# Token scatters issued in another order with a wait each, and the output stage of a mixture-of-experts layer rearranged

## The chip, the cores and the metric

One core of a Trainium2 chip. The metric is the device time of one execution in microseconds (us). Five engines with queues of their own work side by side: TensorE (PE), VectorE (DVE), ScalarE (ACT), GpSimd (POOL) and SyncE (SP), which issues DMAs. ACT and POOL issue DMAs too. Each engine executes its instructions in the order of the program and waits for the others by semaphores.

## The reference

A transformer layer in float32: attention with RMS-normed, rotated q and k, a layer norm, then a mixture of experts (8 experts, top 2, one shared expert) and a second layer norm. 4096 tokens (8 batches of 512), width 256, hidden width 1024. In short:

```python
x = _layernorm(x + attention(x))                       # per batch of 512 tokens
normed = x * rsqrt(mean(x * x) + 1e-8) * norm_weight
shared = maximum(normed @ sw1 + sb1, 0) @ sw2 + sb2     # every token
scores, idx = top_k(sigmoid(normed @ router_w.T), 2)
w = scores / (sum(scores) + 1e-6)
h = maximum(einsum('td,edh->teh', normed, ew1) + eb1, 0)
eo = einsum('teh,eho->teo', h, ew2) + eb2
out = _layernorm(x + shared + (eo of the two chosen experts, weighted by w))
```

## The kernel before

**Front (0 to about 500 us).** Attention for batches c = 0 to 7 runs as a software pipeline. Every engine walks the same counter g from -33 to 209 (`step(g)`), and the work of batch c with offset `off` is done at g = 20 c + off (`due`). So one batch takes 20 positions, and the work of several batches with different offsets is interleaved on each engine. An engine passes from one position to the next as soon as its own waits allow.

Of batch c the rows are normed on POOL at offsets 35 and 39 (`norms`, first instruction L578, and `shifted`, L603); DVE makes the experts' input rows in `xnh` (`normalised`, L1046) and computes each token's two slots in the experts' lists (`ranked`, L1089, `sl_i`). POOL then writes each row to its slots in DRAM (`scatter(c, t, k)`, L590: t is one of 4 tiles of 128 tokens, k is 0 or 1, the first or second expert). A scatter writes the row's tag for k into `xnh` with a memset (L597), then issues one indirect DMA (L599). The tag of k = 1 overwrites that of k = 0 in the same buffer, so it has to wait until the DMA of k = 0 has read it. Before, the four k = 0 are issued at offsets 58, 59, 61, 63 with no wait for each other, and the four k = 1 at 64, 66, 67, 68, all of them after all four k = 0 have landed (`landed`). For the last batch (c = 7) all four k = 1 are at offset 63.

Between the scatters POOL has work for later batches in its queue. In terms of g modulo 20 its order is: 13 and 17 `swap`; 15 and 19 `norms`; 1 `nat_high`, `swap`; 3 `nat_twice`, `nat_high`; 5 `nat_twice`, `swap`; 9 `nat_high`; 11 `nat_twice`, `nat_high`; 13 `nat_twice`. `swap` (L549, L552) is half of the rotation of q and k: DVE adds it in `summed` (L979) one position later. `nat_high` (L561) and `nat_twice` (L568, L569) make float16 copies of q and k; between the two DVE has `nat_low` (L1004), and PE transposes the result. From g = 161 tiles of the shared expert (6 early ones, `early_hidden`, `early_output`, with a bias add on POOL at L629) are interleaved.

**Routed tiles (about 500 to 950 us).** After the last scatter has landed, SP loads the first rows of the experts' lists, and PE turns them (`turn_rows`, L1433). 39 tiles of 256 rows go through two matmul stages: `hidden` (48 matmuls, L1557) and `output` (48, L1573). PE's order is hidden(i+1), output(i). ACT takes hidden's result (8 Relu, L873, 2 casts, L878), DVE forms the low halves (`split_hidden`, L1220), and output waits for these.

**Output stage (the last 100 us).** Tiles 39 to 48 are the last 10 tiles of the shared expert, worked on by PE in the same order. In these steps the 16 output blocks of 256 tokens (jobs n = 0 to 15) are finished: job 0 in step 39, two jobs in each of steps 40 to 44 and in step 48, one in the others. For a job DVE adds the two weighted rows (`add_routed`, L1257) and measures mean and variance (`measured`, L1275 to L1282), POOL makes root and shift (`root`, L666, L668), ACT scales (`finish`, L902) and issues the store (L906). `started` (L1242) adds tile i's output to the residual for a job of the next step and frees the PSUM bank. The last job instead takes tile 48's output by `finish_add` (L1268). At step i the order before is: ACT hidden(i+1), then finish of all jobs of step i-1; DVE split_hidden(i+1), then the jobs of step i, then started(i). SP loads the blocks of job n as soon as job n-6 has been added (`load_rest`, `load_routed`).

Of the kernel before, what the change touches and what calls it, by code (L numbers as in the profile page):

```python
# [16 lines left out]
P = 128  # L17
NB, T, D = 8, 512, 256
NH, HD = 16, 16
NT = T // P  # L20
# [16 lines left out]
TT = 256  # L37
REGION = NTOK + TT
TOPK = 2
N_SHARED = NTOK // TT  # L40
N_EARLY = 6
N_LATE = N_SHARED - N_EARLY
N_ROUTED = (TOPK * NTOK) // TT + NE - 1
N_TILES = N_ROUTED + N_LATE
# [26 lines left out]
NPOS = 20  # L71
# [15 lines left out]
WEIGH = (54,)  # L87
RANK = (56,)
SCATTER = (58, 59, 61, 63)
SCATTER_2 = (64, 66, 67, 68)  # L90
STORE = (39, 43)
STORE_XT = (43, 49)
SPLIT_X = (-33,)
# [6 lines left out]
EARLY_AT = (161, 164, 166, 168, 170, 172, 176, 178, 178, 180, 182, 185, 188, 192,  # L100
            197, 198, 199, 200, 201, 202, 203, 204, 205, 206)
G_FIRST, G_LAST = -33, 209


def tag_position(c, t, k):

    if k == 0:
        return NPOS * c + SCATTER[t]
    return NPOS * c + (SCATTER_2[t] if c < NB - 1 else SCATTER[-1])


TAGGED = sorted(((c, t, k) for c in range(NB) for t in range(len(SCATTER)) for k in range(TOPK)),
                key=lambda job: (tag_position(*job), job[0], job[2], job[1]))


def due(offsets, g):

    return [((g - off) // NPOS, i) for i, off in enumerate(offsets)
            if (g - off) % NPOS == 0 and 0 <= (g - off) // NPOS < NB]
# [24 lines left out]
DEEP = 6  # L144
# [7 lines left out]
def jobs_of(i):  # L152

    k = i - N_ROUTED
    lo = sum(len(step.split()) for step in SPREAD[:k])
    return range(lo, lo + len(SPREAD[k].split()))


def job_of(i):

    return [t for _, t in JOBS].index(i)
# [30 lines left out]
def program(nc, a, S, keep):  # L192
# [86 lines left out]
    with ExitStack() as ctx:  # L279
# [38 lines left out]
        ob = [final(1).rearrange("p (j d) -> p j d", j=2) for _ in range(DEEP)]  # L318
# [26 lines left out]
        with nc.Block() as block:  # L345
            @block.sync
            def _(sp):
# [128 lines left out]
                def load_rest(n):  # L476

                    if n >= DEEP:
                        sp.wait_ge(S("routed_added"), n - DEEP + 1)
                    sp.dma_start(res[n % DEEP], rest(JOBS[n][0])).then_inc(S(f"res_in{n % DEEP}"), 16)  # L480

                def load_routed(n):

                    s = JOBS[n][0]
                    if n >= DEEP:
                        sp.wait_ge(S("routed_added"), n - DEEP + 1)
                    for k in range(TOPK):
                        row = 1 + k * NTOK + s * TT
                        sp.dma_start(yk[n % DEEP][:, k], a["y_tok"][row:row + TT, :].rearrange("(j p) d -> p j d", p=P)
                                     ).then_inc(S(f"y_in{n % DEEP}"), 16)  # L490

                for u in range(2):
                    sp.wait_ge(S(f"pre_stored{u}"), 16 * (N_LATE // 2))
                sp.wait_ge(S("y_done"), N_EARLY + N_ROUTED)
# [3 lines left out]
                    sp.wait_ge(S(f"y_scattered{par}"), 32 * ((N_ROUTED + 1 - par) // 2))  # L498
                for n in range(DEEP):
                    load_routed(n)  # L500
                for n in range(DEEP, N_SHARED):
                    load_rest(n)
                    load_routed(n)
                for n in range(DEEP):
                    sp.wait_ge(S(f"out_stored{n}"), 16 * len(range(n, N_SHARED, DEEP)))

# [1 line left out]
            def _(pool):  # L508
# [81 lines left out]
                def scatter(c, t, k):  # L590

                    if k == 0:
                        pool.wait_ge(S("slots_ready"), c + 1)
                    landed = 2 * NT * (c // 2) + NT * k
                    if landed:
                        pool.wait_ge(S(f"scattered{c % 2}"), 16 * landed)
                    pool.memset(xnh[:, c % 2, t, 2 * D:2 * D + 1], float(P * (k * NTILE + NT * c + t))).then_inc(S("tagged"), 1)  # L597
                    pool.wait_ge(S("tagged"), TAGGED.index((c, t, k)) + 5)
                    pool.indirect_dma_start(  # L599
                        a["xg_rows"], bass.IndirectOffsetOnAxis(ap=sl_i[:, c % 2, t, k:k + 1], axis=0),  # L600
                        xnh[:, c % 2, t, :], None).then_inc(S(f"scattered{c % 2}"), 16)
# [9 lines left out]
                def step(g):  # L611
                    for c, t in due(QN, g - 3):
                        nat_twice(4 * c + t)
                    for c, t in due(QN, g - 1):
                        nat_high(4 * c + t)
                    for c, t in due(ROPE, g):
                        swap(4 * c + t)
                    for c, u in due(NORMS, g):
                        norms(c, u)
                        shifted(c, u)  # L620
                    for c, t, k in TAGGED:
                        if tag_position(c, t, k) == g:
                            scatter(c, t, k)
                    for kind, m, q in early_due(g - 1):
                        if kind == "H" and q == 1:
                            if m == 0:
                                pool.wait_ge(S("b2s_in"), 16)
                            pool.wait_ge(S(f"e_res_in{m % 2}"), 16 * (m // 2 + 1))
                            pool.tensor_tensor(rs[:, m % 2], rs[:, m % 2], b2s[:].unsqueeze(1).broadcast_to([P, 2, D]),  # L629
                                               ALU.add).then_inc(S("e_biased"), 1)  # L630
# [61 lines left out]
            def _(act):  # L692
# [202 lines left out]
                def finish(n):  # L895

                    slot = n % DEEP
                    act.wait_ge(S("f_shift"), n + 1)
                    if n >= DEEP:
                        act.wait_ge(S(f"out_stored{slot}"), 16 * (n // DEEP))  # L900
                    for j in range(2):
                        act.activation(ob[slot][:, j, :], acc[slot][:, j, :], ACT.Identity, bias=shift[:, slot, j:j + 1],  # L902
                                       scale=rstd[:, slot, j:j + 1]).then_inc(S("out_ready"), 1)
                    s = JOBS[n][0]
                    act.wait_ge(S("out_ready"), 2 * n + 2)
                    act.dma_start(a["out"][s * TT:(s + 1) * TT, :].rearrange("(j p) d -> p j d", p=P), ob[slot]  # L906
                                  ).then_inc(S(f"out_stored{slot}"), 16)

                for i in range(N_ROUTED, N_TILES):
                    if i + 1 < N_TILES:  # L910
                        hidden((i + 1) // 2, (i + 1) % 2, True)
                    if i > N_ROUTED:
                        for n in jobs_of(i - 1):
                            finish(n)
                for n in jobs_of(N_TILES - 1):
                    finish(n)

            @block.vector
            def _(dve):
# [373 lines left out]
                for i in range(N_ROUTED, N_TILES):  # L1293
                    if i + 1 < N_TILES:
                        split_hidden((i + 1) // 2, (i + 1) % 2)
                    last = job_of(N_TILES - 1)
                    for n in jobs_of(i):
                        add_routed(n, acc if JOBS[n][1] is not None and n != last else res)
                        if n == last:
                            finish_add(n)  # L1300
                        measured(n)
                    if i < N_TILES - 1:
                        started(job_of(i))

            @block.tensor
            def _(pe):
# [351 lines left out]
```

## Time and profile before

| | us |
|---|---|
| median of 3 runs | 1052.2 |
| lowest to highest | 1046.2 to 1053.57 |
| the profiled execution, whole time | 1053.57 |
| its span on the core | 1051.8 |
| PE busy | 957.1 |
| ACT busy | 634.9 |
| DVE busy | 609.0 |
| POOL busy | 434.9 |

The profile is of one execution. A row of the timeline gives the start, the duration, the engine, the line in the kernel, what it writes and reads, how many instructions are merged, and in brackets how long the engine had been idle and who released it. Times are us from the start of the span.

### The profile page before, as it was taken

To read this page: it belongs to the slowest core of one execution; us is meant where nothing else is said; L and a number is where in the kernel's file an instruction comes from. 1 tells how busy PE (TensorE), PEld (TensorE's weight loads), DVE (VectorE), ACT (ScalarE), POOL (GpSimd) and SP (SyncE) were. 2 spreads that over 40 slices of the span, in tenths; PEclk is the share of its full clock that TensorE was granted. 3 is DMA by queue.
4 is the path that set the end of the run, shared out by engine and by line. 5 is a ranking of instruction groups with operands and counts; after the bars stand their busy time and mean duration, and the time that the engine had idled before them with its cause. 6 is when DMAs were issued, how large, how long until landed. Compare 5 with 4: busy or idle time off the path is not lost.

```text
span 1051.8 us, 26857 instructions
## 1 busy us (share of the span) xinstructions
PE 957.1 (91%) x9244; PEld 730.2 (69%) x9245; DVE 609.0 (58%) x1162; ACT 634.9 (60%) x1023; POOL 434.9 (41%) x644
## 2 busy tenths in 40 slices
PE   4689998989888888799899999999999999999995
PEld 1344554545444445678788989989998998988884
DVE  7876999798979765664234333343333333336974
ACT  4498997878777785444345454554545445455763
POOL 4564566767666664365022132222323223221311
PEclk9999998999889899999999999999999999999998
DMA  6443443534434456566872122121221212119831
GB/s 199 148 159 115 151 148 136 177 130 167 142 122 142 161 190 211 171 226 230 316 253 68 48 71 71 46 73 44 70 71 50 72 41 71 52 52 309 260 110 40
DMA packets 75386, 139.70 MB, mean 133 GB/s; under 512 B 8304, under 2 KB 45424, under 8 KB 75184
## 3 DMA queue, kind: packets, MB, share of 16 engines
q1 hardware_dynamic: 53248, 98.29, 27.7%
q10 hardware_dynamic: 15248, 21.54, 6.9%
q0 software_dynamic: 6816, 18.88, 4.9%
q8 instruction: 46, 0.75, 0.3%
q14 instruction: 28, 0.23, 0.1%
HBM read 80.11 MB, written 58.58 MB: 132 GB/s over the span
## 4 chain that ended last, share of the span: by engine, by line
PE 62%; POOL 11%; DVE 11%; issue 6%; ACT 6%; DMA 3%; ACTq 0%; SPq 0%; POOLq 0%; DVEq 0%
PE hb L1557 24%; PE yb L1573 23%; PE pv_bank L1351 4%; DMA xg_rows<-xnh,sl_i 3%; ACT prob L722 2%; POOL xg_rows L599 2%; PE ma L1360 2%; PE tr L1433 2%; POOL nat L561 2%; PE slot L1329 1%; PE slot L1338 1%; POOL rsum L549 1%; POOL nat L568 1%; PE yb L1450 1%; POOL nat L569 1%
## 5 line engine op out<-in xcount | busy, mean ns | idle before, releaser
L873 ACT ACTIVATE hf<-hb,b 128x256 f32<-128x256 f32 x392 | 161.2, 468 | 253.0 <-PE hb L1557 250.2
L1220 DVE TENSOR_TENSOR hh<-hf,hh 128x1024 f16<-128x1024 f32 x98 | 126.3, 1292 | 184.3 <-ACT hh L878 184.2
L1557 PE MATMUL hb<-xgT,wts 128*128 128x256 f16 x1872 | 210.8, 273 | 0.4 <-ACT hf L873 0.4
L1573 PE MATMUL yb<-wts,hh 128*128 x1872 | 210.7, 273 | 0.0
L653 POOL DMA_INDIRECT y_tok<-yb,dest x78 | 76.2, 977 | 310.0 <-DVE yb L1231 289.2
L1573 PEld LDWEIGHTS yb<-wts,hh 128*128 128x128 f16 x1872 | 183.1, 98 | 21.2
L1557 PEld LDWEIGHTS hb<-xgT,wts 128*128 x1872 | 181.6, 98 | 20.9 <-issue 0.6
L722 ACT ACTIVATE prob<-slot 128x1024 f32<-128x1024 f32 x160 | 162.5, 1044 | 35.8 <-PE slot L1338 35.7
L878 ACT ACTIVATE hh<-hf 128x1024 f16<-128x1024 f32 x98 | 103.6, 1057 | 3.1
L1360 PE MATMUL ma<-wqkv,xTh 128*128 128x512 f16 (+1 forms) x384 | 85.0, 372 | 15.3 <-DVE xTh L940 9.9
L1329 PE MATMUL slot<-stk 64*128 64x128 f16 (+3 forms) x512 | 65.0, 313 | 34.2 <-ACT prob L722 13.5
L1231 DVE SCALAR_TENSOR_TENSOR yb<-yb,b2bc 128x512 f32<-128x512 f32 x39 | 27.0, 691 | 108.5 <-PE yb L1573 106.8
L1351 PE MATMUL pv_bank<-prob,vst 128*32 128x512 f32 (+3 forms) x1024 | 82.2, 465 | 1.1 <-ACT prob L722 1.1
L599 POOL DMA_INDIRECT xg_rows<-xnh,sl_i x64 | 74.2, 1159 | 17.9 <-POOL xnh L597 17.7
L1360 PEld LDWEIGHTS ma<-wqkv,xTh 128*128 128x128 f16 x384 | 39.0, 106 | 43.6 <-issue 30.3
L1351 PEld LDWEIGHTS pv_bank<-prob,vst 128*32 128x32 f32 x1024 | 31.3, 115 | 51.3 <-issue 44.6
L1329 PEld LDWEIGHTS slot<-stk 64*128 64x128 f16 x512 | 17.5, 95 | 65.7 <-issue 36.2
L1338 PE MATMUL slot<-mask_b,ident_b 128*128 128x256 bf16 (+1 forms) x320 | 57.7, 263 | 0.0
L1557 PE MATMUL hb<-xgT,wts_s 128*128 128x256 f16 x480 | 54.0, 273 | 0.0
L1573 PE MATMUL yb<-wts_s,hh 128*128 128x256 f16 x480 | 53.9, 273 | 0.0
L1557 PEld LDWEIGHTS hb<-xgT,wts_s 128*128 128x128 f16 x480 | 47.0, 98 | 5.4
L1573 PEld LDWEIGHTS yb<-wts_s,hh 128*128 128x128 f16 x480 | 47.0, 98 | 5.4
(174 smaller groups left out, 1432.1 us busy)
## 6 DMA issues: line engine op xcount, KB each, us to landing
stage<-in_w_all SPq DMA_DIRECT2D x36, 512.0 KB, 4.8
w_split<-chunk_hl SPq DMA_DIRECT2D x36, 512.0 KB, 2.9
wts<-w_split SPq DMA_DIRECT2D x8, 2048.0 KB
xg<-xg_rows ACTq DMA_DIRECT2D x37, 264.0 KB, 2.7
wts<-y_tok SPq DMA_DIRECT2D x32, 256.0 KB, 5.2
xTf<-in_xT SPq DMA_DIRECT2D x8, 512.0 KB, 3.8
xin<-in_x SPq DMA_DIRECT2D x8, 512.0 KB, 5.3
resid<-y SPq DMA_DIRECT2D x16, 256.0 KB, 4.1
```

The costliest lines, as they stand in the source:

```text
L599: pool.indirect_dma_start(a["xg_rows"], bass.IndirectOffsetOnAxis(ap=sl_i[:, c % 2, t, k:k + 1], axis=0), xnh[:, c % 2, t, :], None).then_ ...
L653: pool.indirect_dma_start(a["y_tok"], bass.IndirectOffsetOnAxis(ap=dest[:, slot, j:j + 1], axis=0), yb[:, par, j, :], None).then_inc(S(f"y ...
L722: act.activation(dst, src, ACT.Exp, scale=ATT_SCALE).then_inc(S("exp_done"), 1)
L873: act.activation(hf[:, c, :], hb[c // 2][:, (c % 2) * TT:(c % 2) * TT + TT], ACT.Relu, bias=bias, scale=1.0 / WS).then_inc(S("relu_done"), 1)
L878: act.activation(hh[:, par, 0, cs, :], hf[:, cs, :], ACT.Copy).then_inc(S("h_hi"), 1)
L1220: dve.tensor_tensor(hh[:, par, 1, cs, :], hf[:, cs, :], hh[:, par, 0, cs, :], ALU.subtract).then_inc(S("h_lo"), 1)
L1329: pe.matmul(slot[:, 512 * x + col:512 * x + col + T - P * j], stk[rows, par, 1, pr, P * j:P * j + P], stk[rows, par, 0, pr, P * j:T], star ...
L1338: last = pe.matmul(out, ident_b[:], mask_b[:, 0:diag[0], :], start=False, stop=True, skip_group_check=True)
L1351: last = pe.matmul(pv_bank[32 * r:32 * r + 32, P * j:T], vst[:, c % 2, j, 4 * g + r, :], prob[:, g % 2, r, SEG[j]:SEG[j] + T - P * j], sta ...
L1360: last = pe.matmul(out, xTh[:, c % 2, x, k, P * t:P * t + P], wqkv[:, y, k, cols], start=(n == 0), stop=(n == len(pieces) - 1))
L1557: last = pe.matmul(hb[hc // 2][:, (hc % 2) * TT:(hc % 2) * TT + TT], weights(e, c, w, hc * P, P), xgT[:, par, x * DC + c, :], start=(n == ...
L1573: last = pe.matmul(ybank[par][:, j * D:(j + 1) * D], hh[:, par, x, hc, P * j:P * j + P], weights(e, DC + hc * D // CH, w, hc * D % CH, D), ...
```

## The change

**Scatters.** `SCATTER_2` and `tag_position` are gone. Of each tile t, k = 0 is issued at 58, 59, 61, 63 and k = 1 one position later; where both fall on one position, k = 1 of the tile before comes first. Each scatter now waits until every earlier scatter of batches of its parity has landed (`before`), instead of one wait for the four k = 0.

**Output stage.** The store of a job goes from ACT's queue to SP's, which loads for job n + 6 only after it has issued the store of job n. On ACT, step i finishes job n - 1 for each job n of step i, thus in steps 40 to 44 the first job of the same step. On DVE started(i) comes before the jobs of step i, not after.

```diff
-SCATTER_2 = (64, 66, 67, 68)
-def tag_position(c, t, k):
-    if k == 0:
-        return NPOS * c + SCATTER[t]
-    return NPOS * c + (SCATTER_2[t] if c < NB - 1 else SCATTER[-1])
-TAGGED = sorted(((c, t, k) for c in range(NB) for t in range(len(SCATTER)) for k in range(TOPK)),
-                key=lambda job: (tag_position(*job), job[0], job[2], job[1]))
+TAGGED = [(c, t, k) for c in range(NB) for t in range(len(SCATTER)) for k in range(TOPK)]
+TAGGED.sort(key=lambda job: (NPOS * job[0] + SCATTER[job[1]] + job[2], -job[2]))
...
+                def store(n):
+
+                    s = JOBS[n][0]
+                    sp.wait_ge(S("out_ready"), 2 * n + 2)
+                    sp.dma_start(a["out"][s * TT:(s + 1) * TT, :].rearrange("(j p) d -> p j d", p=P), ob[n % DEEP]
+                                 ).then_inc(S(f"out_stored{n % DEEP}"), 16)
...
-                for n in range(DEEP, N_SHARED):
-                    load_rest(n)
-                    load_routed(n)
+                for n in range(N_SHARED):
+                    store(n)
+                    if n + DEEP < N_SHARED:
+                        load_rest(n + DEEP)
+                        load_routed(n + DEEP)
...
-                    landed = 2 * NT * (c // 2) + NT * k
-                    if landed:
-                        pool.wait_ge(S(f"scattered{c % 2}"), 16 * landed)
+                    before = 2 * NT * (c // 2) + 2 * t + k
+                    if before:
+                        pool.wait_ge(S(f"scattered{c % 2}"), 16 * before)
...
-                    for c, t, k in TAGGED:
-                        if tag_position(c, t, k) == g:
-                            scatter(c, t, k)
+                    for c, t in due(SCATTER, g - 1):
+                        scatter(c, t, 1)
+                    for c, t in due(SCATTER, g):
+                        scatter(c, t, 0)
...
-                    s = JOBS[n][0]
-                    act.wait_ge(S("out_ready"), 2 * n + 2)
-                    act.dma_start(a["out"][s * TT:(s + 1) * TT, :].rearrange("(j p) d -> p j d", p=P), ob[slot]
-                                  ).then_inc(S(f"out_stored{slot}"), 16)
...
-                    if i > N_ROUTED:
-                        for n in jobs_of(i - 1):
-                            finish(n)
-                for n in jobs_of(N_TILES - 1):
-                    finish(n)
+                    for n in jobs_of(i):
+                        if n >= 1:
+                            finish(n - 1)
+                finish(N_SHARED - 1)
...
+                    if i < N_TILES - 1:
+                        started(job_of(i))
                     for n in jobs_of(i):
                         add_routed(n, acc if JOBS[n][1] is not None and n != last else res)
                         if n == last:
                             finish_add(n)
                         measured(n)
-                    if i < N_TILES - 1:
-                        started(job_of(i))
```

## Rows read from the trace of the kernel before

**Rows 1.** the page: the span, PE, and engines in the chain that ended last

```profile
span 1051.8 us, 26857 instructions
PE 957.1 (91%) x9244; PEld 730.2 (69%) x9245; DVE 609.0 (58%) x1162; ACT 634.9 (60%) x1023; POOL 434.9 (41%) x644
...
PE 62%; POOL 11%; DVE 11%; issue 6%; ACT 6%; DMA 3%; ACTq 0%; SPq 0%; POOLq 0%; DVEq 0%
```

**Rows 2.** busy time by stretch: start, end, length, engines, clock, DMA

```profile
225.00:274.00 49.00, 43.66 (x456) 24.41 (x456) 44.64 (x95) 39.27 (x55) 33.13 (x53) 0.93 0.46 159
...
960.00:1052.00 92.00, 79.41 (x728) 70.93 (x725) 69.18 (x181) 53.63 (x102) 20.66 (x32) 0.95 0.51 163
```

**Rows 3.** POOL's timeline around the scatters of batch 1

```profile
234.46 1.32 POOL L599 DMA_INDIRECT xg_rows<-xnh,sl_i  x1 [0.29 <-POOL xnh L597]
...
238.42 1.13 POOL L599 DMA_INDIRECT xg_rows<-xnh,sl_i  x1 [0.28 <-POOL xnh L597]
...
241.61 1.09 POOL L599 DMA_INDIRECT xg_rows<-xnh,sl_i  x1 [0.28 <-POOL xnh L597]
...
244.22 0.10 POOL L597 MEMSET xnh<- 128x1 f16 x1 [1.51 <-DMA xg_rows<-xnh,sl_i]
...
244.60 1.30 POOL L599 DMA_INDIRECT xg_rows<-xnh,sl_i  x1 [0.28 <-POOL xnh L597]
...
248.38 0.09 POOL L597 MEMSET xnh<- 128x1 f16 x1
```

**Rows 4.** DVE's timeline, same place

```profile
248.53 0.69 DVE L979 TENSOR_TENSOR rsum<-rot,rsum 128x512 f32<-128x512 f32 x1 [1.66 <-POOL rsum L552]
```

**Rows 5.** L599 at 170 to 360 us, issue to landing

```profile
DMA to landing us min/median/max: 2.4/2.8/6.1
```

**Rows 6.** L599 at 370 to 500 us, issue to landing

```profile
DMA to landing us min/median/max: 2.4/3.2/6.6
```

**Rows 7.** POOL's timeline, batches 4, 6 and 7

```profile
383.02 1.31 POOL L599 DMA_INDIRECT xg_rows<-xnh,sl_i  x1 [0.29 <-POOL xnh L597]
...
403.19 0.72 POOL L578 TENSOR_TENSOR vv<-vv,keep_mhalf 128x2 f32<-128x2 f32 x1 [6.59 <-DVE vv L1041]
...
459.29 1.31 POOL L599 DMA_INDIRECT xg_rows<-xnh,sl_i  x1 [0.29 <-POOL xnh L597]
...
495.43 0.96 POOL L599 DMA_INDIRECT xg_rows<-xnh,sl_i  x1 [0.28 <-POOL xnh L597]
```

**Rows 8.** PE's timeline where the routed tiles begin

```profile
501.78 0.62 PE L1433 MATMUL tr<-keep_ident,xg 128*128 128x128 f16 x8 [3.02 <-DMA xg<-xg_rows]
```

**Rows 9.** timeline of the output stage, parts of one step

```profile
960.54 0.68 DVE L1242 SCALAR_TENSOR_TENSOR wts<-yb,wts 128x512 f32<-128x512 f32 x1
...
962.44 1.09 ACT L902 ACTIVATE wts<-wts,shift_f,rstd_f 128x256 f32<-128x256 f32 x2 [4.91 <-POOL shift_f L668]
...
964.09 1.57 ACT L873 ACTIVATE hf<-hb,b 128x256 f32<-128x256 f32 x4 [0.55 <-ACT wts L902]
...
968.24 1.06 ACT L878 ACTIVATE hh<-hf 128x1024 f16<-128x1024 f32 x1
...
1020.45 1.23 DVE L1220 TENSOR_TENSOR hh<-hf,hh 128x1024 f16<-128x1024 f32 x1 [1.40 <-ACT hh L878]
...
1021.59 1.79 DVE L1257 SCALAR_TENSOR_TENSOR wts<-wts,keep_weights 128x256 f32<-128x256 f32 x4
...
1024.72 0.16 DVE L1282 TENSOR_SCALAR var_eps<-mean_var 128x2 f32<-128x2 f32 x1
...
1025.73 0.20 POOL L668 TENSOR_TENSOR shift_f<-rstd_f,mean_neg_f 128x2 f32<-128x2 f32 x1
```

**Rows 10.** timeline of the output stage, its end

```profile
1028.77 10.64 PE L1573 MATMUL yb<-wts_s,hh 128*128 128x256 f16 x96
...
1035.27 0.69 DVE L1242 SCALAR_TENSOR_TENSOR wts<-yb,wts 128x512 f32<-128x512 f32 x1
...
1041.24 0.69 DVE L1268 SCALAR_TENSOR_TENSOR wts<-yb,wts 128x512 f32<-128x512 f32 x1 [0.15 <-DVE wts L1257]
```

## The prediction

> **What bounds the kernel now.** Start with the page: busy times, then the chain that ended last [rows 1]. PE leads, but POOL and DVE hold a tenth of the chain each. Then read the same by stretch [rows 2], since the share is an average over stages. In one batch period of the front (225 to 274 us, the span of 20 positions) DVE is busy for 44.64 of 49 us and PE for 43.66, ACT and POOL less. So no engine is free, and what moves one of them moves the ring. In the output stage PE is the bound: its two last outputs run as 96 matmuls without a gap [rows 10], 5.3 us for 48, and a step is hidden plus output, some 10.5 us.
>
> Where does POOL bind in the front? In its timeline around the scatters of batch 1 [rows 3] it is busy at every row from 234.46 on, and its one wait is of 1.51 us (ahead of 244.22) for the four k = 0 to land. Behind the scatters in its queue stands `swap`, which ends when the memset of 248.38 begins, and DVE's add of it starts at 248.53 after 1.66 us of idleness whose releaser is that swap [rows 4]. POOL is thus late here, and DVE waits for it now. That is the spot that the change meets.
>
> **Scatters, batches 0 to 3.** The work is the same: eight memsets, eight DMAs. New is a wait ahead of each for the one before to land, in place of one wait for four. The price of a link comes from rows 3: issue at 241.61, landed at about 244.17, memset 244.22, next issue 244.60, so 0.43 us go by between landing and the next issue. From issue to landing it is 2.4 us at the least, 2.8 in the median, 6.1 at the most at 170 to 360 us [rows 5]. I take the median, a link of 3.2 us. The issue itself keeps POOL for some 1.15 us, and the rest of the link POOL stands, unless its queue holds other work: 2.64 us at position 1 modulo 20 (from 235.78, the end of the issue at 234.46, to 238.42), 2.06 at position 3 (239.55 to 241.61), 2.48 at position 5 (245.90 to 248.38, where the memset follows).
>
> After the norms of position 19 the queue now holds k = 1 of tile 0 and k = 0 of tile 1, then at 0 k = 1 of tile 1, at 1 work and k = 0 of tile 2, at 2 k = 1, at 3 work and k = 0 of tile 3, at 4 k = 1, and at 5 work. Issues, with the start of rows 3 at 234.46: 237.7 and 240.9 (bare links); plus 1.15 and 2.64, 244.7 (landing covered); 247.9 (bare); plus 1.15 and 2.06, 251.2 (just covered); 254.4 (bare). Plus 1.15 and 2.48, the swap ends at 258.0, where it ended at 248.38. DVE's add is 9.6 us later. The `nat_high` and `nat_twice` in between are late by 6 to 9 us too; PE's transposes and DVE's `nat_low` wait for those, so the other engines cannot go on in the meantime. Behind this add the queue of DVE holds its whole share of the next positions.
>
> Does the ring catch up? DVE has 4.4 us of idleness in the period [rows 2], and 1.66 of these lie in the wait that I have already counted. At most 2.7 us could come back, if all the rest could be used, and I see no reason for that, as the other waits of DVE are for POOL and PE, which are late as well. So 9.6 us a batch. It counts for batches 0 to 3, whose scatters (g from 58 to 124) lie among swaps and copies of later batches (the last swap is at g = 125): 4 x 9.6 = 39 us. With landings at the floor of 2.4 us the four bare links give 1.6 back, 8.0 a batch and 32. At 3.2, the later median [rows 6], the four bare and the just covered link add 2.0, 11.6 a batch and 46.
>
> The Trainium skill ("DMA: Bandwidth & Descriptors", section "Anatomy of one DMA — SWDGE (gpsimd) path") gives a GpSimd DMA about 2.0 us fixed plus its bytes at 436 GB/s. For 128 rows of 1056 bytes that is an estimate of 2.3 us, below the floor of rows 5 and well below the medians: the trace shows more. By that page a link would be 2.7 us, the front part about 31 us and the late part about 1 instead of 12.5, so the whole about 1094 us.
>
> **Scatters, batches 4 and 5.** Only norms follow in POOL's queue. From the issue at 383.02 six links of 3.2 and one issue end at 403.5; the next norms start at 403.19, after 6.59 us of idleness [rows 7]. The cover is just used up; batch 5 has a wider gap. I put 1 us, and 6 if landings take 4 us.
>
> **Scatters, batches 6 and 7.** Here the chain itself is the bound: the last scatter is issued at 495.43, and PE stands 3.02 us until 501.78 for the rows that SP loads behind it [rows 7, 8]. After: from 459.29, the second issue of batch 6, six links to its last, then 1.15 + 0.38 to the first of batch 7, and seven links. With the median of the late stretch, 3.2 us [rows 6], a link is 3.63 us: 459.29 + 21.8 + 1.5 + 25.4 = 508.0, which is 12.5 us later than 495.43. At 2.8 us it is 7 us. At 4.5, a value between median and the 6.6 at most, 29 us. PE's cover ends at 498.8, so all of it shows. I take 12.5.
>
> **Output stage.** The store on SP's queue instead of ACT's costs nothing: SP has only the loads in its queue here, and each of them stands behind a store that comes first in time anyway. The loads for job n + 6 now come after finish(n) instead of after its add; they are needed three steps (31 us) later, so this is hidden by two steps at least. Taking the DMA issue off ACT gains nothing while PE is the bound.
>
> The order on ACT and DVE does cost. In steps 40 to 44 ACT must finish the first job of step i before hidden(i+2), and this job now waits behind started(i), thus behind split_hidden(i+1), which itself waits for ACT's hidden(i+1). That closes a ring which before was open, as the finish belonged to the step before. Once around [rows 9]: hidden from 964.09 to the end of its second cast, 969.30, 5.21; then split's second half 1.17 (1.14 to the next start); started 0.65; add and measure from 1021.59 to the end of 1024.72's row, 3.29; root to the end of 1025.73's row 1.05; finish 1.09 and 0.05 of semaphore. Sum 12.5 against PE's 10.5. First turn: DVE at 960.54 does two halves of split (2.3) and started (0.65), then 3.29, 1.05 and 1.14: finish(1) ends at 969.0, and hidden(42) starts there and not at 964.09. PE has cover for that. Four turns on, hidden(46) starts at 1019.0 and its low halves are ready 6.5 us later, 1025.5. PE wants them for output(46) at 1028.77 - 2 x 5.32 = 1018.1 [rows 10]. So PE is 7.4 us late. From step 45 on there is one job a step and the finish is of the step before, so it stays at that. The root beside a busy DVE may be slower by some tenths: up to 9.
>
> At the end DVE had started(47) at 1035.27, and from there to `finish_add` at 1041.24 5.97 us [rows 10]. Now job 13 (3.2) lies in between as well, and the start is y_done(47) at 1028.77 + 5.32 = 1034.1: 1043.3, 2 us later. Together 9.5 us.
>
> **Sum.** 39 + 1 + 12.5 + 9.5 = 62 us on the profiled execution's 1053.6: 1115.6. That execution is the slowest of the three shown, 1.4 above the median, so the forecast is 1114 us. Lower bounds: 32 + 0 + 7 + 7 = 46, 1098; upper: 46 + 6 + 29 + 11 = 92, 1144.
>
> **Rivals.**
> (A) The ring absorbs part: DVE uses all 4.4 us of its idleness. Then 4 x (9.6 - 4.4) = 21, the late chain at 2.8 us 7, output stage 9.5: 38 us, 1090. For it: DVE is free for that much. Against: it is waiting for POOL in it. 0.12.
> (B) Landings are slow. Each scatter now stands alone against stores and loads in bursts; rows 5 and 6 have 6.1 and 6.6 us. At a mean of 4.5, 1.7 more on five links in four batches is 34, and the late chain 17 more: 1165. 0.08.
> (C) The output ring does not bind, since ACT's finish comes in time: the rest stands, 62 - 7.4, 1107. 0.06.
> (D) It gets faster. The landing is over when POOL comes to the next scatter, as 20 positions take 49 us, 2.45 each, and the old wait goes: 1.5 to 1.7 us in each of four batches and 4 us late, 10 us in all, 1042 if the output stage cost nothing. It would need POOL to be idle between positions, and rows 3 show it back to back; it decides if the output stage costs less than 10 us. 0.02.
> (E) The change does not do what it says: the links are there, but no engine is bound to POOL, and only the output stage's 9.5 show. 1062. 0.02.
>
> **How the numbers follow.** My own case has 0.70, at 1098 to 1144. It, A and C lie in 1090 to 1145; B, D and E are left out, with 0.12, and some of the edges. A time within 1% of 1052 is about what cannot be told from no change. D gives 0.02 for faster by over 1%, E 0.02 for within 1%, the other four 0.96 for slower.
>
> **What would show it.** The memsets of L597 idle behind the DMAs of L599 some 6 times a batch, 56 waits in all near 1.3 to 2 us where there were few. The idleness of DVE's L979 ahead of the add of position 6 near 10 us, four times. The first `turn_rows` of PE (L1433) at 501.8 + 39 + 1 + 12.5 = 554. From there to the output stage the same 440 us. In the output stage ACT's hidden starts 12.5 us apart for four steps, with L902 waiting for L668; PE's output idle ahead for some 2 us. It would be wrong if the add of position 6 is late by 4 us or less, or if landings average well above 3.2.

## The result and the profile after

The changed kernel takes 1135.84 us in the median of 4 runs against 1052.24, a ratio of 1.0805 with a 95% interval of 1.0761 to 1.0848: 84 us slower. 1114 had been forecast, in a range of 1090 to 1145. The profiled execution after has a span of 1138.7 us, 86.9 more than that of [rows 1]; it lies 4.6 us above the median of the changed kernel and the one before 1.3 above its own, so some 3 of the 86.9 us belong to this one execution.

The page of the kernel after, the same parts as in [rows 1]:

```profile
span 1138.7 us, 26863 instructions
PE 963.4 (85%) x9244; PEld 734.4 (64%) x9245; DVE 600.0 (53%) x1162; ACT 633.2 (56%) x1023; POOL 426.7 (37%) x644
...
PE 48%; DMA 15%; DVE 12%; POOL 11%; issue 8%; ACT 5%; SPq 0%; DVEq 0%; POOLq 0%; ACTq 0%
PE yb L1568 19%; PE hb L1552 19%; DMA xg_rows<-xnh,sl_i 14%; PE pv_bank L1346 2%; PE ma L1355 2%; PE tr L1428 2%; DVE wts L1252 1%; ACT hf L873 1%; POOL nat L560 1%; POOL xg_rows L598 1%; PE slot L1324 1%; POOL y L607 1%; ACT hh L878 1%; POOL vv L577 1%; POOL rsum L548 1%
```

PE is busy for 6.3 us more and no other engine for more than before: what was added is waiting. In the chain that ended last DMA has gone from 3% to 15%, and 14% of the span is one group of transfers, the scatters (`xg_rows<-xnh,sl_i`).

The view of waits (engine, line, waited for: us in total, times, longest), first of the kernel before and then of the one after, whose lines lie a few lower (L596 is the memset L597, L974 the add L979, L560 the copy `nat_high`):

```profile
POOL xnh L597 <- DMA xg_rows<-xnh,sl_i: 23.2, 8, 5.2
```

```profile
POOL xnh L596 <- DMA xg_rows<-xnh,sl_i: 101.2, 43, 6.7
DVE nat L999 <- POOL nat L560: 56.2, 16, 10.0
...
PE ma L1365 <- POOL nat L568: 44.3, 7, 10.8
...
DVE rsum L974 <- POOL rsum L551: 21.5, 8, 6.1
```

8 waits of POOL have become 43, and they reach DVE and PE through the work that is queued behind them. DVE feels them at three places of a batch, not at one. Batch 1 again, where [rows 3] and [rows 4] are of the kernel before; POOL's timeline after:

```profile
245.50 1.32 POOL L598 DMA_INDIRECT xg_rows<-xnh,sl_i  x1 [0.29 <-POOL xnh L596]
250.11 0.10 POOL L596 MEMSET xnh<- 128x1 f16 x1 [3.29 <-DMA xg_rows<-xnh,sl_i]
250.79 0.96 POOL L598 DMA_INDIRECT xg_rows<-xnh,sl_i  x1 [0.59 <-POOL xnh L596]
254.92 0.10 POOL L596 MEMSET xnh<- 128x1 f16 x1 [3.17 <-DMA xg_rows<-xnh,sl_i]
...
261.68 0.10 POOL L596 MEMSET xnh<- 128x1 f16 x1 [1.51 <-DMA xg_rows<-xnh,sl_i]
...
266.93 0.10 POOL L596 MEMSET xnh<- 128x1 f16 x1 [2.18 <-DMA xg_rows<-xnh,sl_i]
...
270.12 0.10 POOL L596 MEMSET xnh<- 128x1 f16 x1 [1.51 <-DMA xg_rows<-xnh,sl_i]
...
273.28 0.71 POOL L551 TENSOR_TENSOR rsum<-qk_raw,stab 128x256 f32<-128x256 f32 x1
```

and DVE's timeline, where it waits for POOL:

```profile
256.99 1.16 DVE L999 TENSOR_TENSOR nat<-qn,nat 128x512 f16<-128x512 f32 x1 [9.97 <-POOL nat L560]
...
264.78 0.69 DVE L999 TENSOR_TENSOR nat<-qn,nat 128x512 f16<-128x512 f32 x1 [2.90 <-POOL nat L560]
...
274.09 0.69 DVE L974 TENSOR_TENSOR rsum<-rot,rsum 128x512 f32<-128x512 f32 x1 [6.08 <-POOL rsum L551]
```

From the issue at 245.50 to the end of the swap at 273.99 it is 28.5 us, where it was 13.9 (234.46 to 248.38) and where 23.5 had been forecast. The landings differ: two of 4.1 to 4.5 us (the waits of 3.29 and 3.17), and others where POOL waits only 1.51, behind an issue of about 1: these took 2.4 to 2.6. What else was on the DMA engines shows in SP's timeline:

```profile
242.04 0.32 SPq L413 DMA_DIRECT2D w_split<-chunk_hl  x1
242.41 0.43 SPq L345 DMA_DIRECT2D stage<-in_w_all  x1
242.88 0.78 SPq L420 DMA_DIRECT2D xin<-in_x  x1
245.19 0.38 SPq L369 DMA_DIRECT2D resid<-y  x1
248.28 0.34 SPq L376 DMA_DIRECT2D xnT_rows<-xnT  x1
```

Some 1.5 MB are asked for from 242.0 to 242.9, and two stores follow.

Marks on the way give the balance. The first is the issue behind the norms of position 19 in each batch (185.1 us in batch 0 before, 186.1 after), the others can be read in [rows 7] and [rows 8] and here, for the kernel after, first POOL, then PE:

```profile
429.51 1.31 POOL L598 DMA_INDIRECT xg_rows<-xnh,sl_i  x1 [0.29 <-POOL xnh L596]
...
516.41 1.31 POOL L598 DMA_INDIRECT xg_rows<-xnh,sl_i  x1 [0.29 <-POOL xnh L596]
...
571.60 0.98 POOL L598 DMA_INDIRECT xg_rows<-xnh,sl_i  x1 [0.28 <-POOL xnh L596]
```

```profile
577.92 1.03 PE L1428 MATMUL tr<-keep_ident,xg 128*128 128x128 f16 x8 [23.62 <-DMA xg<-xg_rows]
...
1065.20 5.41 PE L1568 MATMUL yb<-wts_s,hh 128*128 128x256 f16 x48 [0.21 <-DVE hh L1215]
...
1072.21 5.41 PE L1552 MATMUL hb<-xgT,wts_s 128*128 128x256 f16 x48 [1.59 <-ACT hf L873]
...
1084.83 5.41 PE L1552 MATMUL hb<-xgT,wts_s 128*128 128x256 f16 x48 [1.51 <-ACT hf L873]
...
1113.63 10.64 PE L1568 MATMUL yb<-wts_s,hh 128*128 128x256 f16 x96
```

| stretch | before | after | more | forecast |
|---|---|---|---|---|
| start to the scatter of batch 0 | 185.1 | 186.1 | 1.0 | 0 |
| from there to batch 4's (batches 0 to 3) | 197.9 | 243.4 | 45.5 | 39 |
| to batch 6's (batches 4 and 5) | 76.3 | 86.9 | 10.6 | 1 |
| to the last scatter (batches 6 and 7) | 36.1 | 55.2 | 19.1 | 12.5 |
| to the last two outputs of PE | 533.3 | 542.0 | 8.7 | 7.4 |
| to the end | 23.0 | 25.1 | 2.0 | 2 |

They sum to 86.9. The rows are of single executions and carry some 5 us of spread: the kernels of experiments 2, 6, 7 and 10, whose scatters are those of before, take 195.5 to 202.3 us for batches 0 to 3, 71.7 to 74.0 for batches 4 and 5 and 30.9 to 36.2 for batches 6 and 7. Experiment 1, with the scatters of the change, takes 242.9, 84.2 and 55.1. So all three excesses are real, and each is good to some 5 us.

PE's granted clock fell with the waiting. The stretch of batches 0 to 3 by the view of [rows 2], before and after:

```profile
185.12:383.02 197.90, 174.27 (x1839) 97.01 (x1837) 165.53 (x369) 157.73 (x211) 133.83 (x204) 0.92 0.45 150
```

```profile
186.09:429.51 243.42, 181.64 (x1827) 100.81 (x1825) 160.21 (x369) 156.72 (x210) 129.14 (x205) 0.85 0.37 122
```

About the same number of matmuls keeps PE busy for 7 us more here. That is no second cause beside the waits. From the issue behind the norms to the end of the swap POOL takes 24.4, 28.5, 26.6 and 26.4 us in batches 0 to 3, against 14.2, 13.9, 15.5 and 15.4 before. These are 46.9 us more in all, and 45.5 are lost, so POOL's chain alone accounts for the stretch.

PE now stands 23.62 us where it stood 3.02 [rows 8]. Behind that its granted clock is 0.50 from 571.6 to 582.0 us (1.2 of 2.4 GHz), and the eight matmuls of a turn take 1.03 us instead of 0.62. In the output stage PE has a gap ahead of four hiddens (1.25, 1.59, 1.51 and 1.59 us) and one of 0.2 to 0.3 us ahead of each output that follows, and ACT's finish of the first job of a step comes 12.6 us apart:

```profile
1057.72 1.09 ACT L902 ACTIVATE wts<-wts,shift_f,rstd_f 128x256 f32<-128x256 f32 x2 [5.47 <-POOL shift_f L668]
...
1070.34 1.09 ACT L902 ACTIVATE wts<-wts,shift_f,rstd_f 128x256 f32<-128x256 f32 x2 [5.47 <-POOL shift_f L668]
```

### The profile page after: what moved, and what is told of

It is laid out like the page before. It is cut to its first block, busy times and chain, and to the rows that moved or that the text cites. A ratio compares the mean times of both kernels' runs of the same rounds, so it can differ in the third digit from the quotient of the medians.

```text
span 1138.7 us, 26863 instructions
## 1 busy us (share of the span) xinstructions
PE 963.4 (85%) x9244; PEld 734.4 (64%) x9245; DVE 600.0 (53%) x1162; ACT 633.2 (56%) x1023; POOL 426.7 (37%) x644
## 4 chain that ended last, share of the span: by engine, by line
PE 48%; DMA 15%; DVE 12%; POOL 11%; issue 8%; ACT 5%; SPq 0%; DVEq 0%; POOLq 0%; ACTq 0%
PE yb L1568 19%; PE hb L1552 19%; DMA xg_rows<-xnh,sl_i 14%; PE pv_bank L1346 2%; PE ma L1355 2%; PE tr L1428 2%; DVE wts L1252 1%; ACT hf L873 1%; POOL nat L560 1%; POOL xg_rows L598 1%; PE slot L1324 1%; POOL y L607 1%; ACT hh L878 1%; POOL vv L577 1%; POOL rsum L548 1%
## 5 line engine op out<-in xcount | busy, mean ns | idle before, releaser
L653 POOL DMA_INDIRECT y_tok<-yb,dest x78 | 76.2, 976 | 311.0 <-DVE yb L1226 298.5
L1346 PE MATMUL pv_bank<-prob,vst 128*32 128x512 f32 (+3 forms) x1024 | 79.4, 452 | 1.1 <-ACT prob L722 1.1
L598 POOL DMA_INDIRECT xg_rows<-xnh,sl_i x64 | 68.4, 1069 | 24.3 <-POOL xnh L596 24.3
L1365 PE MATMUL ma<-keep_ident,nat 128*128 128x128 f16 x256 | 21.6, 233 | 49.1 <-POOL nat L568 44.3
L812 ACT ACTIVATE stk<-ma 128x1024 f16<-128x1024 f16 x32 | 33.6, 1049 | 50.7 <-PE ma L1365 50.7
```

The lines of the kernel that those rows point to most:

```text
L598: pool.indirect_dma_start(a["xg_rows"], bass.IndirectOffsetOnAxis(ap=sl_i[:, c % 2, t, k:k + 1], axis=0), xnh[:, c % 2, t, :], None).then_ ...
L653: pool.indirect_dma_start(a["y_tok"], bass.IndirectOffsetOnAxis(ap=dest[:, slot, j:j + 1], axis=0), yb[:, par, j, :], None).then_inc(S(f"y ...
L1346: last = pe.matmul(pv_bank[32 * r:32 * r + 32, P * j:T], vst[:, c % 2, j, 4 * g + r, :], prob[:, g % 2, r, SEG[j]:SEG[j] + T - P * j], sta ...
```

## The experiments

All are compared with the kernel before on the same chip, by ratio. Each starts from the kernel before or the changed one, as its edit says.

**1. The scatters alone.** The changed kernel's scatter part on the kernel before, without the output part. Its core:

```diff
-                    landed = 2 * NT * (c // 2) + NT * k
+                    before = 2 * NT * (c // 2) + 2 * t + k
...
-                    for c, t, k in TAGGED:
-                        if tag_position(c, t, k) == g:
-                            scatter(c, t, k)
+                    for c, t in due(SCATTER, g - 1):
+                        scatter(c, t, 1)
+                    for c, t in due(SCATTER, g):
+                        scatter(c, t, 0)
```

> The kernel before with the scatters' order and waits of the changed kernel, and the old output stage. My theory: the two parts add up. The trace of the changed kernel puts the first turn of rows (L1428) 76 us later than before (577.9 against 501.8), and the rest 11 us longer. So this gives the 84 us of the medians less 11: 1125 us. Rival, the scatters' delay is partly an effect of the output stage's loads and stores: under 1115. Rival, the landings differ by chance from run to run: an interval wider than 5 us.

Measured 1.0738 (1.0693 to 1.0783), 1127.45 us. The first rival falls, and the two parts add up (see experiment 2). The interval is 9 us wide, but the four times, 1124.4 to 1130.0, lie no further apart than those of the kernel before, 1045.9 to 1053.1, so the landings add no spread that can be told.

**2. The output stage alone**, the other half of the change (the edits of experiments 6, 7 and 10 together).

> The kernel before with the new output stage alone. My theory: the ring of hidden, split, started, the first job and its finish takes 12.6 us against PE's 10.5 for four steps, and the end gets 2 us longer: 1063 us. Rival, the ring bound only because the front had moved the loads: 1052 to 1055.

Measured 1.0111 (1.0069 to 1.0153), 1060.41 us. In its trace PE has four gaps of 0.68, 1.59, 1.52 and 1.59 us ahead of the hiddens, as in the changed kernel but for the first. The excesses, 7.4% and 1.1%, add up to 8.5% where both together gave 8.05%, inside the intervals. No effect of one part on the other can be told.

**3. The first scatter of each pair without a wait.** In the changed kernel:

```diff
-                    before = 2 * NT * (c // 2) + 2 * t + k
+                    before = 2 * NT * (c // 2) + (2 * t + 1 if k else 0)
```

> The changed kernel, in the same order, but a scatter of k = 0 waits for no other of its batch; k = 1 still waits for all before it. If it is the landing waits, about half of the links of each batch go: in batch 1 the chain from the norms to the swap shrinks from 28.5 us to about 22.6 (before: 13.9). Front +25 to +30 in batches 0 to 3, 3 in batches 4 and 5, 5 in batches 6 and 7, output stage 11: about 1095 to 1100 us. If it is the order that costs (the places in POOL's queue) and not the waits: about 1136, as in the changed kernel.

Measured 1.0493 (1.0451 to 1.0534), 1100.66 us. The order is that of the changed kernel, and with 18 of 43 waits 3.1 of the 8.05% are gone. From its view of waits:

```profile
POOL xnh L596 <- DMA xg_rows<-xnh,sl_i: 54.3, 25, 6.1
```

The waiting fell by 46.9 us against the changed kernel and the span by 42.9 (1138.7 to 1095.8). The last scatter is 33.8 us later than before with 31.1 us more of waiting, and in the changed kernel 76.2 us later with 78.0 more. So the order by itself costs nothing that shows; what it does to the price of a wait is seen in experiment 5. By the marks batches 0 to 3 lose 31 us here instead of 45.5, batches 4 and 5 gain 3.5 instead of losing 10.6, where I had expected a loss of 3, and batches 6 and 7 lose 6 instead of 19.

**4. SP's DMAs away from the scatters.** In the changed kernel:

```diff
-STORE = (39, 43)
-STORE_XT = (43, 49)
+STORE = (46, 50)
+STORE_XT = (47, 51)
-LOAD_XIN = (20,)
+LOAD_XIN = (26,)
```

> The changed kernel with SP's other DMAs moved away from the positions of the scatters: the stores of the residual at offsets 46 and 50 instead of 39 and 43, of the turned rows at 47 and 51 instead of 43 and 49, the load of x at 26 instead of 20. In the changed kernel the first links of a batch took 4.1 to 4.5 us from issue to landing and later ones mostly 2.4. Theory 'burst': these share the DMA engines with about 1.3 MB of stores and loads issued just ahead; moved, the first links fall towards 2.6 and each of batches 0 to 3 gains 2 to 4 us, the whole some 8 to 16 us: 1120 to 1128. Rival 'the first link of a batch is slow by itself': no change, 1136, with 4.3 us still in the first links.

Measured 1.0804 (1.0759 to 1.0848), 1134.72 us: no gain. But the first links did change as forecast. POOL's timeline, batch 1:

```profile
244.97 1.32 POOL L598 DMA_INDIRECT xg_rows<-xnh,sl_i  x1 [0.29 <-POOL xnh L596]
247.88 0.10 POOL L596 MEMSET xnh<- 128x1 f16 x1 [1.59 <-DMA xg_rows<-xnh,sl_i]
...
251.04 0.10 POOL L596 MEMSET xnh<- 128x1 f16 x1 [1.51 <-DMA xg_rows<-xnh,sl_i]
...
264.37 0.10 POOL L596 MEMSET xnh<- 128x1 f16 x1 [3.47 <-DMA xg_rows<-xnh,sl_i]
```

The waits of 3.29 and 3.17 are 1.59 and 1.51, and the one at 266.93, 2.18, is 3.47: the slow landing went to another link. Over all it is 98.8 us of waiting against 101.2. The time part of the expectation failed: here a chain of some 26 us in each period met the traffic somewhere. By the marks batches 0 to 3 take 239.6 us instead of 243.4, and in batches 1 and 2 a link further on takes 6.1 and 6.2 us to land instead of 4.8 and 4.6.

**5. The old places, a wait for each.** In the kernel before:

```diff
-                    landed = 2 * NT * (c // 2) + NT * k
-                    if landed:
-                        pool.wait_ge(S(f"scattered{c % 2}"), 16 * landed)
+                    before = 2 * NT * (c // 2) + NT * k + t
+                    if before:
+                        pool.wait_ge(S(f"scattered{c % 2}"), 16 * before)
```

> The kernel before, scatters at their old positions, but each waits for every earlier one of its parity, as many waits as in the changed kernel. Theory 'where the wait stands': with landings of 2.4 to 4.5 us only the wait at position 3 after work of 2.6 us, the one at position 4 (there already) and the bare ones at 7 and 8 show, and those at 7 and 8 fall into the idleness that POOL has at positions 9 to 11; batch 7 (five scatters at one position) pays some 7 links, 10 to 13 us: 1052 + 5 + 12, about 1062 to 1072. Rival 'the number of waits': as in the first experiment, about 1127.

Measured 1.0414 (1.0379 to 1.0449), 1094.71 us. Neither: 44 us, a good half of what the scatters cost in the changed kernel. The waiting is the same, 95.2 us in 42 waits. By the marks batches 0 to 3 lose 16.3 us where the changed kernel loses 45.5; 4 and 5 lose 6.9, and 6 and 7 18.3, nearly as much as in the changed kernel. So in the middle of the front the place of a wait decides, and at its end, where the chain is the bound, it does not. In batch 1 only the first two of four waits stand ahead of the swap, which ends 2.2 us later than before where it ended 14.6 later in the changed kernel; the other two lie behind it, where POOL had waited for DVE. My expectation had the rule but priced too many links as covered, and had no landings above 4.5 us, while single waits here are 5.1 to 7.0. Batch 1, POOL, with the same place of the kernel before after it:

```profile
243.03 0.10 POOL L597 MEMSET xnh<- 128x1 f16 x1 [1.14 <-DMA xg_rows<-xnh,sl_i]
...
250.49 0.10 POOL L597 MEMSET xnh<- 128x1 f16 x1 [2.17 <-DMA xg_rows<-xnh,sl_i]
...
257.59 0.10 POOL L597 MEMSET xnh<- 128x1 f16 x1 [1.53 <-DMA xg_rows<-xnh,sl_i]
...
260.85 0.10 POOL L597 MEMSET xnh<- 128x1 f16 x1 [1.52 <-DMA xg_rows<-xnh,sl_i]
...
263.61 1.13 POOL L568 COPY nat<-nat 128x512 f16<-128x512 f16 x1 [0.79 <-DVE nat L1004]
```

```profile
257.31 1.13 POOL L568 COPY nat<-nat 128x512 f16<-128x512 f16 x1 [2.97 <-DVE nat L1004]
```

**6. ACT's order of the finishes alone.** In the kernel before:

```diff
-                    if i > N_ROUTED:
-                        for n in jobs_of(i - 1):
-                            finish(n)
-                for n in jobs_of(N_TILES - 1):
-                    finish(n)
+                    for n in jobs_of(i):
+                        if n >= 1:
+                            finish(n - 1)
+                finish(N_SHARED - 1)
```

> The kernel before with ACT's order of the finishes alone (job n - 1 for each job n of step i); started still behind the jobs, the store still in ACT's queue. My theory: this order closes the ring. Without started in it the ring is 0.6 us shorter, with the DMA issue on ACT 0.5 longer: about 12.5 us a step for four steps, so 7 us slower, 1057 to 1059, and nothing lost at the end. Rival 'both orders together are needed': 1050 to 1052.

Measured 1.0082 (1.0056 to 1.0107), 1058.64 us. PE has four gaps of 1.47, 1.65, 1.57 and 1.65 us ahead of the hiddens, 12.7 us apart:

```profile
984.94 5.42 PE L1556 MATMUL hb<-xgT,wts_s 128*128 128x256 f16 x48 [1.47 <-ACT hf L873]
...
997.63 5.42 PE L1556 MATMUL hb<-xgT,wts_s 128*128 128x256 f16 x48 [1.65 <-ACT hf L873]
```

This order alone closes the ring.

**7. `started` first alone.** In the kernel before:

```diff
+                    if i < N_TILES - 1:
+                        started(job_of(i))
                     for n in jobs_of(i):
...
-                    if i < N_TILES - 1:
-                        started(job_of(i))
```

> The kernel before with started(i) ahead of the jobs of step i on DVE alone. My theory: no ring, since the finishes belong to the step before; only the end pays, 2 us: 1052 to 1055, and PE without a gap to its last output. Rival 'both orders together are needed': the same here. Rival 'this order alone is the cause': 1060.

Measured 1.0016 (0.9991 to 1.0041), 1050.47 us against 1049.38. PE has no gap up to its last outputs:

```profile
1027.83 10.64 PE L1573 MATMUL yb<-wts_s,hh 128*128 128x256 f16 x96
```

The span is 1052.9, so from PE's last matmul (1038.5) to the end it is 14.4 us, before 12.4 (1039.4 to 1051.8, [rows 10]): the 2 us of the forecast are in the trace, while the times cannot tell them from nothing.

**8. The last batch's scatters at once.** In the kernel before:

```diff
-    if k == 0:
-        return NPOS * c + SCATTER[t]
-    return NPOS * c + (SCATTER_2[t] if c < NB - 1 else SCATTER[-1])
+    if c == NB - 1:
+        return NPOS * c + SCATTER[0]
+    return NPOS * c + (SCATTER_2[t] if k else SCATTER[t])
```

> The kernel before with all eight scatters of the last batch at g = 198, the first place where their slots are known, instead of 198, 199, 201, 203. If the chain of these is what PE waits for (3 us of idleness ahead of the first turn of rows and 0.9 ahead of the second), the last lands some 4 to 6 us earlier and PE's two gaps close: 3 to 4 us faster, 1048. Rival: the wait of the four k = 1 moves ahead of the bias add of the early tiles and delays these instead: no change or slower.

Measured 0.9974 (0.9952 to 0.9996), 1046.98 us: 2.7 us faster than the kernel before by the ratio, barely outside what noise gives, and the lowest median of all. The last scatter is issued at 491.3 (495.4 before), and PE turns both tiles' rows without a gap:

```profile
500.85 1.06 PE L1433 MATMUL tr<-keep_ident,xg 128*128 128x128 f16 x16
...
511.45 0.62 PE L1433 MATMUL tr<-keep_ident,xg 128*128 128x128 f16 x8 [1.69 <-DMA xg<-xg_rows]
```

The 3.02 us of [rows 8] are gone, but 1.69 us stand at the next one. That this is what the edit did is not shown. The traces of experiments 2, 6 and 7, which leave these scatters where they were, have no gap there either; experiment 7's row is

```profile
502.62 1.06 PE L1433 MATMUL tr<-keep_ident,xg 128*128 128x128 f16 x16
```

and that kernel is no faster than the one before. PE waits for the chain in some executions and not in others: 3.0 us in the one before and 3.1 in experiment 10's.

**9. Experiment 4, and the chunks of weights early.**

```diff
-    return [k for k in range(N_CHUNKS) if CHUNK_AT + k * 19 // 4 == g]
+    return [k for k in range(N_CHUNKS) if CHUNK_AT + k * 3 == g]
```

> The fourth experiment's kernel, and the 36 chunks of expert weights that are split in the front (each a load of 512 KB and a store of 512 KB by SP) every 3 positions instead of every 4.75, so that the last is at g = 88 and batches 2 and 3 (g 98 to 124) scatter without this traffic. Read it from POOL's waits at L597's place, not from the time, since batches 0 and 1 get more traffic. Theory 'what else is on the DMA engines': in batches 2 and 3 every wait ahead of a bare link is 1.5 to 1.6 us (landing 2.4 to 2.6), with none of 3 us or more, where the changed kernel had 3.2 and 5.1 and the fourth experiment 3.6 and 5.2. Rival 'the length of a landing is chance, or belongs to the place in the chain': one or two waits of 3 to 5 us in each batch as before.

Measured 1.0819 (1.0762 to 1.0876), 1136.61 us. What was to be read is batches 2 and 3. Batch 3 in POOL's timeline:

```profile
378.33 1.31 POOL L598 DMA_INDIRECT xg_rows<-xnh,sl_i  x1 [0.29 <-POOL xnh L596]
381.57 0.10 POOL L596 MEMSET xnh<- 128x1 f16 x1 [1.93 <-DMA xg_rows<-xnh,sl_i]
...
384.72 0.10 POOL L596 MEMSET xnh<- 128x1 f16 x1 [1.51 <-DMA xg_rows<-xnh,sl_i]
...
391.49 0.10 POOL L596 MEMSET xnh<- 128x1 f16 x1 [1.51 <-DMA xg_rows<-xnh,sl_i]
...
397.67 0.10 POOL L596 MEMSET xnh<- 128x1 f16 x1 [1.52 <-DMA xg_rows<-xnh,sl_i]
400.15 0.72 POOL L548 TENSOR_TENSOR rsum<-qk_raw,stab 128x256 f32<-128x256 f32 x1
```

In batches 2 and 3 all eight waits are 1.49 to 1.93 us, where the changed kernel had waits up to 3.21 and 5.09, and there is no fifth in batch 2, which had one. From 378.33 to the end of the swap it is 23.2 us, what the prediction had for a batch (23.5). In batches 0 and 1, with more traffic, single waits are 5.00 and 3.35. The DMA engines are busy for 0.14 and 0.17 of the periods of batches 2 and 3, in the changed kernel for 0.36 and 0.41. The edit also moves the chunks' work on ACT (L848) and DVE (L1200), 1.1 and 1.2 us each, so the length of these periods says nothing about the chain. But experiment 4 moved SP's DMAs alone, and the long landings moved with them. So it is the other traffic that makes a landing long, in this kernel SP's.

**10. The store by SP alone.** In the kernel before, with `store(n)` on SP as in the change and the DMA taken out of ACT's `finish`:

```diff
-                for n in range(DEEP, N_SHARED):
-                    load_rest(n)
-                    load_routed(n)
+                for n in range(N_SHARED):
+                    store(n)
+                    if n + DEEP < N_SHARED:
+                        load_rest(n + DEEP)
+                        load_routed(n + DEEP)
```

> The kernel before with the stores of the output on SP's queue, and SP's loads for job n + 6 behind the store of job n, nothing else. My theory: no effect, within 1 us. Rival: the later loads delay jobs 6 to 10, 1 to 3 us slower.

Measured 1.0015 (0.9988 to 1.0041), 1053.68 us against 1051.05. No effect that can be told; up to 4 us are not excluded.

## Why the prediction was right, and where it was not

The time lies in the range, 22 us above the forecast. Point by point, by its own steps:

- **POOL is late at the add of position 6, and a wait there goes through to DVE and PE.** Shown. DVE's waits for POOL's swap and copies are in the trace, the chain to the swap is 46.9 us longer over four batches where 45.5 are lost, and experiment 3 gives back 43 us for 47 us of waiting. Rival A, that DVE's idleness absorbs part, falls with that: the exchange is nearly one to one in the changed order. Experiment 5 shows the cover that there is, at positions 7 and 8, which the changed order does not use.
- **Batches 0 to 3, 39 us.** 45.5. The number of bare links was right (4, and the one at position 3 just at the edge), their length was not: I took the median of 2.8 us for all. Of the 64 landings after, 34 took 2.4 to 2.6 us, 10 took 2.8 to 3.4 and 20 took 3.8 to 8.2. Each batch has one to three long ones in its chain, in two batches at the link of position 3 as well, which then shows. A chain adds up its links, so their mean counts and not their median: it is 3.1 us in these four batches. It was to be had before. The 16 landings of batches 1 and 3 that the trace before shows have a mean of 3.5 us, and with it the same sum gives 52 us (an estimate, 0.7 more on five links in four batches). Experiment 9 gives 23 us for a batch without the chunks' traffic.
- **Batches 4 and 5, 1 us.** 10.6: this step failed. The cover, 6.59 us of POOL's idleness [rows 7], was used up by short links already, as I had worked out, so most of each long landing showed. I put 6 us as a bound for landings of 4 us, and took 1. In the kernel after the chain of batch 4 is 28.7 us (forecast 20.5), and two of the waits in this stretch are 5.52 and 6.70 us. The traffic of this stretch (the weights of experts and the shared expert's loads) was to be seen before.
- **Batches 6 and 7, 12.5 us.** 19.1. The mechanism holds: PE waits 23.62 us for the rows behind the chain, experiment 3 cuts the 19.1 to 6, and experiment 5 has 18.3 with the waits at other places. That all of a delay shows holds for the execution before that I had read; in others PE has work until the rows are there (experiment 8). The median of 3.2 us was again too short: batches 5 and 7 before have a mean of 3.8, and the last four batches after one of 3.6; in the kernel after a single wait of 6.71 us and two near 3.5 stand in this stretch.
- **The ring of the output stage, 12.5 us a step and 7.4 us in all.** 12.6 a step, which is as near as rows of single instructions allow, and 8.7 us from the last scatter to PE's last outputs, of which PE's gaps in the stage are 6.9. Another 0.9 lies between the first turn and the first hidden (7.20 us instead of 6.26), where the granted clock is low; for that the prediction had nothing. The main gaps stand ahead of the hiddens, behind ACT's Relu, and not ahead of the outputs, as I had written. Rival C falls with experiment 2. Experiments 6, 7 and 10 show which of the three edits it is: the order of the finishes.
- **The end, 2 us.** 2.0, and experiment 7 has it alone.
- **The store on SP's queue costs nothing.** Not contradicted; experiment 10 leaves room for 4 us.
- Rivals D and E fall with the first experiment: the scatters alone cost 7.4%. Rival B, landings of 4.5 us in the mean, was right in part: it was put at 1165 us and 0.08. The mean of the 64 landings after is 3.35 us, and the scatters' three rows hold 22.7 of the 24.9 us by which the profiled span exceeds the sum of the forecast. That the time still lies in the range is in part luck: batches 4 and 5 went 4.6 us over their upper bound of 6, and the bound of 29 us for batches 6 and 7 had room for it.
- The signs that I had given came out in part. POOL waits 43 times and not 56. The first turn is at 577.9 and not 554. DVE's add of position 6 waits 6.1 us at the most and not near 10, since the longest wait, 9.97, stands earlier in DVE's queue, ahead of `nat_low`. Landings well above 3.2 us in the mean, my sign of being wrong, did not come: 3.35.
- Of the Trainium skill ("DMA: Bandwidth & Descriptors", section "Anatomy of one DMA — SWDGE (gpsimd) path") I had said that its 2.3 us are too short for this trace. For a scatter alone it is near: 2.4 us. The trace agrees there and differs in traffic, and the sum by it alone, 1094 us, is further off than the forecast.

What makes one landing in traffic take 4 us and another 8 was not taken apart; the experiments show only that moving the traffic moves the long landings.

## What to carry to other kernels

A wait for a DMA to land, in the queue of an engine that others wait for, costs its whole length wherever the queue holds no other work, so many transfers behind one wait are cheaper than a wait for each; where waits are needed, put them at places where the engine would wait anyway. Price a landing by what else is on the DMA engines at that place (issue by issue, from the timeline) and not by a median over the kernel; where links stand in a chain, sum them or take their mean. When a consumer's work is moved one step earlier in an in-order queue, add up the ring that this closes: here 12.6 us against a step of 10.5.

## What had not been expected of the hardware

- An indirect scatter of 128 rows takes 2.4 to 2.6 us from issue to landing in 34 of 64 cases in the kernel after, and up to 8.2 with SP's loads and stores beside it; the median is 2.6 and the mean 3.35.
- PE's granted clock in the stretch of batches 0 to 3 is 0.85 with the waits and 0.92 without, and 0.50 behind 23.6 us of idleness.
- Between the memset and the issue behind it POOL stands 0.28 us in most links, as before, but 0.59 in many of those that follow a wait, and once 0.90; in total 24.3 us for 64 scatters in the changed kernel and 17.9 in the kernel before and in experiment 3. The cause is open.
